# Attention and a routed expert layer in one kernel: two expert tiles ahead of the tile tables, an earlier fill, and the output bias on TensorE

### What does this kernel compute?

```python
def attention(x, Qw, Kw, Vw):                    # x is 1 x 4096 x 256
    Q, K, V = x @ Qw, x @ Kw, x @ Vw
    s = einsum('bqd,bkd->bqk', Q, K) / sqrt(256) + causal_mask
    return einsum('bqk,bkd->bqd', softmax(s), V)

def ffn(x, W_in, b_in, W_gate, b_gate, W1, b1, W2, b2, W_out, b_out):
    t = x @ W_in + b_in                          # 4096 x 256
    probs = softmax(t @ W_gate + b_gate)         # 8 experts
    topv, topi = top_k(probs, 2)                 # two experts for each row, weights scaled to sum 1
    route = zeros.at[rows, topi].set(topv / sum(topv))
    mid = relu(einsum('nd,edh->neh', t, W1) + b1)    # hidden width 1024
    eout = einsum('neh,ehd->ned', mid, W2) + b2
    return einsum('ne,ned->nd', route, eout) @ W_out + b_out

x = x + attention(layernorm(x), ...)
return x + ffn(layernorm(x), ...)
```

### What does the change do?

All three blocks become one. Of the expert that has the most rows after unit 8 (the ninth unit), the first two tiles are taken out of the tables: `choose_star` picks it, its weights are loaded once for both tiles while attention still runs, and the plan gets items that split them (`w1h`, `w2h`, `w1l`, `w2l`) and bring in the first rows (`x0t`, `x0h`, `x0l`). TensorE goes on to tile 0 behind the last unit's routing; VectorE makes the tables, now for 37 tiles, inside tile 0. The routed buffer is filled from the start of the kernel in 17 whole transfers, one for each unit, and a unit's scatter waits for its own. The bias is added by a product of a row of ones with the two parts of `b_out`, accumulated in the same bank of PSUM; the residual rows are no longer changed. Work buffers of the expert stage are kept for the whole kernel, and the last stage reuses some of them. The parts that only move in depth are left out here.

```diff
+    EARLY = 2
+    TT = NTILES - EARLY
+    STAR_U = 8
...
     plan = make_plan(NT)
+    for anchor, item in ((("qk", NT - 1, NCH - 1), ("first_loads",)), (("pv", NT - 1, 4), ("w1h",)),
+                         (("pv", NT - 1, 5), ("w2h", 0)), (("pv", NT - 1, 5), ("x0t",)),
+                         (("pv", NT - 1, 6), ("w2h", 2)), (("pv", NT - 1, 6), ("w1l", 0)),
+                         (("pv", NT - 1, 6), ("x0l",)), (("pv", NT - 1, 6), ("x0h",)),
+                         (("ln2", NH, 2), ("w1l", 1)), (("fT", NH), ("w2l", 0)), (("place", NH, 2), ("w2l", 2))):
+        plan.insert(plan.index(anchor) + 1, item)
...
-                    elif it == ("place", NH - 2, 0):
-                        sp.wait_ge(counted, 1)
-                        for e in range(E):
-                            r = sp.snap(sp.value_load(pad_row[0:1, e:e + 1], min_val=0,
-                                                      max_val=E * REGION - 2 * TS))
-                            sp.dma_start(xs[bass.ds(r, 2 * TS), :].rearrange("(p a) d -> p a d", p=P),
-                                         pad[:].unsqueeze(1).to_broadcast([P, 2 * TS // P, ROW])).then_inc(padded, 16)
...
+            def fill(u):
+                if u >= 2:
+                    sp.wait_ge(padded[u % 2], 16 * (u // 2))
+                sp.dma_start(xs[0:E * REGION, :].rearrange("(e u p a) d -> u p e (a d)", e=E, a=2, p=P)[u],
+                             pad[:].rearrange("p a d -> p (a d)").unsqueeze(1).to_broadcast([P, E, 2 * ROW]))\
+                  .then_inc(padded[u % 2], 16)
...
+            fill(0)
+            fill(1)
...
+                if it[0] == "xT" and it[1] + 2 <= NH:
+                    fill(it[1] + 2)
...
+                elif it[0] == "first_loads":
+                    sp.wait_ge(scores_full, chunk0[NT])
+                    sp.wait_ge(b1_stored, 16)
+                    for t in range(EARLY):
+                        sp.dma_start(xr[t][:], xs[bass.ds(star_r + t * TS, TS), :].rearrange(
+                            "(a q) d -> q a d", q=P)).then_inc(in_x[t], 16)
+                        if t == 0:
+                            sp.dma_start(w1r[1], W1[bass.ds(star_e, 1), :, :].rearrange(
+                                "a (c q) n -> q (a c) n", q=P)).then_inc(in_w1[1], 16)
+                            sp.dma_start(w2r[1], W2[bass.ds(star_e, 1), :, :].rearrange(
+                                "a (c q) n -> q (a c) n", q=P)).then_inc(in_w2[1], 16)
...
-                        if u == NH - 1:
-                            pool.wait_ge(padded, 16 * (E + 1))
+                    pool.wait_ge(padded[u % 2], 16 * (u // 2 + 1))
...
-                for h in range(NH):
-                    xt = xall[:, 2 * h:2 * h + 2, :]
-                    pool.tensor_tensor(xt, xt,
-                                       bo[:].unsqueeze(1).to_broadcast([P, 2, D]), ALU.add).then_inc(xb_done, 1)
...
-                keep_warm(pe, ps_o[0], 22)
...
-                keep_warm(pe, ps_o[0], 12)
-                rows(0, 0, True)
...
+                    if i == NT - 1 and c == NCH - 1:
+                        keep_warm(pe, ps_o[0], 8)
+                elif kind == "x0t":
+                    pe.wait_ge(scores_out, chunk0[NT])
+                    rows(0, 0, True)
...
+                    pe.matmul(ps_y[k % NR][:], ones_row[:], bo[:].rearrange("k t d -> k (t d)"),
+                              start=True, stop=False)
                     for t in range(2):
...
+                             [w[:, c, :] for w in wo], False, t == 1 and c == DC - 1)
...
+                    if s == 0 and h == STAR_U + 1:
+                        choose_star()
...
+            def tile(t, p, head, last, splits=True, tables_here=False, late=False):
+                for q in range(HQ):
...
+                    if splits and q < DC and not late:
+                        split_w1(t, 1 - p, q)
+                if not last:
+                    rows_lo(t + 1)
+                if late:
+                    for c in range(DC):
+                        split_w1(t, 1 - p, c)
+                if splits:
+                    for q in range(HQ):
+                        split_w2(t, 1 - p, q)
+                if tables_here:
+                    make_tables()
...
+            tile(0, 0, True, False, False, True)
+            tile(1, 1, True, False, late=True)
```

More of the change, by code:

```diff
@@ L359, in build_kernel @@
             scattered = sem("scattered")
-            counted = sem("counted")
-            padded = sem("padded")
+            padded = [sem(f"padded{p}") for p in range(2)]
+            pad_tile = sem("pad_tile")
             b1_in = sem("b1_in")
@@ L438, in _ @@
[L438 to L476, removed]
-                        pool.tensor_copy(trow[:, at, :, D], target[:, tiles, :]).then_inc(t_ready, 1)
-                    elif it[0] == "place" and it[2] == 1:
-                        u = it[1]
-                        at, tiles = slots_of(u, NT), tiles_of(u)
-                        pool.wait_ge(slots_ready, u + 1)
-                        if u == NH - 1:
-                            pool.wait_ge(padded, 16 * (E + 1))
-                        pool.wait_ge(t_ready, tiles.stop + u + 1)
-                        for s in range(at.start, at.stop):
-                            for k in range(K2):
-                                pool.indirect_dma_start(
-                                    xs, bass.IndirectOffsetOnAxis(ap=slot[:, tiles.start + s - at.start, k:k + 1],
-                                                                  axis=0),
-                                    trow[:, s, k, :], None, bounds_check=E * REGION - 1).then_inc(scattered, 16)
-                pool.wait_ge(scattered, 16 * K2 * NT)
@@ new lines, in build_kernel @@
+        HQ = HC // 2
+        w1_1 = [sbk(f"w11{k}", [P, DC, F], F32R) for k in "hl"]
+        w2_1 = sbk("w21", [P, HC, 2, D], F32R)
+        w1r = [w1r0, sbk("w1r1", [P, DC, F], F32)[:]]
+        w2r = [w2r0, sbk("w2r1", [P, HC, D], F32)[:]]
+        xr = [sbk(f"xr{p}", [P, 2, ROW], F32) for p in range(2)]
+        b1s = [sbk(f"b1s{p}", [P, HC], F32) for p in range(2)]
+        b2s = [sbk(f"b2s{p}", [P, D], F32) for p in range(2)]
+        xrT = [sbk(f"xrT{k}", [P, DC, TS], F32R) for k in "hl"]
@@ L939, in build_kernel @@
+        mid = sbk("mid", [P, HC, TS], F32)
+        midT = [sbk(f"midT{k}", [P, HC, TS], F32R) for k in "hl"]
+        esb = [sbk(f"esb{p}", [P, 2, D], F32) for p in range(2)]
+        eidx = [sbk(f"eidx{p}", [P, 2], U32) for p in range(2)]
         XG = 8
@@ L942, in build_kernel @@
         wo = [sbk(f"wo{k}", [P, DC, D], F32R) for k in "hl"]
-        bo = sbk("bo", [P, D], F32)
+        bo_raw = sbk("bo_raw", [2, 2, D], F32)
+        bo_hi = sbk("bo_hi", [2, D], F32R)
+        bo = sbk("bo", [2, 2, D], F32R)
+        bo_sign = sbk("bo_sign", [2, 1], F32)
+        bo_sign_i = sbk("bo_sign_i", [2, 1], I32)
+        ones_raw = sbk("ones_raw", [2, P], F32)
+        ones_row = sbk("ones_row", [2, P], F32R)
+        bo_zero = sem("bo_zero")
+        bo_const = sem("bo_const")
         wo_in = sem("wo_in")
@@ L1051, in _ @@
-            @block.gpsimd
-            def _(pool):
-                def store(t, p, head):
-                    if not head:
-                        pool.wait_ge(e_stored[p], 32 * half(t))
-                    pool.wait_ge(in_x[p], 16 * (half(t) + 1))
-                    pool.tensor_copy(eidx[p][:], xr[p][:, :, D]).then_inc(idx_done, 1)
-                    pool.wait_ge(idx_done, t + 1)
-                    pool.wait_ge(e_out, t + 1)
-                    for s in range(2):
-                        pool.indirect_dma_start(
-                            yk, bass.IndirectOffsetOnAxis(ap=eidx[p][:, s:s + 1], axis=0), esb[p][:, s, :], None,
-                            bounds_check=K2 * S - 1, oob_is_err=False).then_inc(e_stored[p], 16)
-                for t in range(NTILES):
-                    store(t, t % 2, t < 2)
@@ L1070, in _ @@
-            @block.scalar
-            def _(act):
-                def split_w1(t, p, c):
-                    if c == 0:
-                        act.wait_ge(in_w1[p], 16 * (half(t) + 1))
-                    nc.scalar.copy(w1[p][0][:, c, :], w1r[p][:, c, :]).then_inc(w1_hi, 1)
-                def split_w2(t, p, q):
-                    if q == 0:
-                        act.wait_ge(in_w2[p], 16 * (half(t) + 1))
-                    nc.scalar.copy(w2[p][:, 2 * q:2 * q + 2, 0, :], w2r[p][:, 2 * q:2 * q + 2, :]).then_inc(w2_hi, 1)
-                def rows_hi(t):
-                    act.wait_ge(xt_full, t + 1)
-                    nc.scalar.copy(xrT[0][:], ps_x[:].rearrange("q (c n) -> q c n", c=DC)).then_inc(xt_hi, 1)
-                def tile(t, p, last):
-                    for q in range(HQ):
-                        if q == 0:
-                            act.wait_ge(in_b[p], 32 * (half(t) + 1))
-                        act.wait_ge(hid_full, t * HQ + (q + 1))
-                        for k in range(2):
```

(247 more changed lines are left out.)

1386 lines of the change are left out of this document (666 added, 720 removed).

### What did one profiled run look like?

One profiled execution on the slowest core, in us unless ns is written; L12 is line 12 of the kernel. 1 busy time (PEld: TensorE's weight loads), 2 busy tenths in 40 slices (PEclk: granted clock), 3 DMA queues, 4 the chain that ended last, 5 costly groups with the idle time before them and its releaser, 6 DMA issues.

```text
span 1099.2 us, 21079 instructions
## 1 busy us (share of the span) xinstructions
PE 1049.6 (95%) x6919; PEld 950.9 (87%) x6919; DVE 900.2 (82%) x2339; ACT 549.7 (50%) x1218; POOL 214.0 (19%) x265
## 2 busy tenths in 40 slices
PE   7999999999999999999669999999999999999948
PEld 7888888888888888888569999999999999999838
DVE  6988887877777777676469999999999999999588
ACT  3434444443444434344326666656656656656234
POOL 1001111110111111011112222223223223222350
PEclk9999999999999999999889999999999999999969
DMA  3212111110111010001976766766776676676657
GB/s 94 77 49 68 58 59 46 57 49 24 59 49 39 25 44 31 29 29 39 173 209 216 251 228 214 245 238 214 232 252 208 218 263 214 219 252 221 185 193 246
DMA packets 118366, 154.37 MB, mean 140 GB/s; under 512 B 14940, under 2 KB 100126, under 8 KB 118304
## 3 DMA queue, kind: packets, MB, share of 16 engines
q1 hardware_dynamic: 111488, 136.76, 39.1%
q0 software_dynamic: 6816, 16.83, 4.3%
HBM read 123.85 MB, written 31.54 MB: 141 GB/s over the span
## 4 chain that ended last, share of the span: by engine, by line
PE 90%; DVE 5%; DMA 1%; ACT 1%; issue 1%; POOL 0%; POOLq 0%; DVEq 0%
PE ps_e L1159 13%; PE ps_o L697 10%; PE ps_h L39 7%; PE ps_h L40 7%; PE ps_h L41 7%; PE ps_e L1161 7%; PE ps_s L39 5%; PE ps_s L41 5%; PE ps_s L40 5%; PE ps_o L699 5%; PE ps_t L682 5%; PE ps_m L39 2%; PE ps_m L41 2%; PE ps_m L40 2%; PE ps_x L1129 2%; PE ps_o L246 1%
## 5 line engine op out<-in xcount | busy, mean ns | idle before, releaser
L1159 PE MATMUL ps_e<-w,midTh 128*128 128x512 f32 x624 | 225.4, 404 | 0.0
L1094 ACT ACTIVATE mid<-ps_h,b1s 128x256 f32<-128x256 f32 x312 | 132.1, 480 | 164.0 <-PE ps_h L41 159.4
L1161 PE MATMUL ps_e<-w,midTl 128*128 128x256 f32 x624 | 175.5, 281 | 0.0
L1062 POOL DMA_INDIRECT expert_rows<-esb,eidx x78 | 103.2, 1323 | 355.0 <-DVE esb L1217 333.6
L1159 PEld LDWEIGHTS ps_e<-w,midTh 128*128 128x128 f32 x624 | 117.4, 188 | 27.2
L534 ACT ACTIVATE scores<-scores,negm 128x512 f32<-128x512 f32 (+2 forms) x144 | 98.8, 687 | 80.6 <-DVE negm L817 80.6
L1161 PEld LDWEIGHTS ps_e<-w,midTl 128*128 128x128 f32 x624 | 118.3, 190 | 0.0
L811 DVE CUSTOM_DVE_ANT_0 scores<-ps_s,causal 128x512 f32<-128x512 f32 (+2 forms) x144 | 92.9, 645 | 26.9 <-PE ps_s L41 17.1
L1201 DVE TENSOR_TENSOR midTl<-mid,midTh 128x512 fp32r<-128x512 f32 x156 | 108.0, 692 | 5.3
L487 POOL DMA_INDIRECT routed_rows<-trow,slot x64 | 62.9, 983 | 236.2 <-DVE slot L897 208.8
L697 PE MATMUL ps_o<-V,PT0h 128*128 128x512 f32 x272 | 103.0, 412 | 1.9 <-DVE PT0l L824 1.8
(11 more groups left out here) (228 smaller groups left out, 2861.4 us busy)
## 6 DMA issues: line engine op xcount, KB each, us to landing
scores<-in_L_ffn_W_dram SPq DMA_DIRECT2D x40, 1024.0 KB, 7.4
w1r<-in_L_ffn_W_dram SPq DMA_DIRECT2D x19, 1024.0 KB, 5.1
w2r<-in_L_ffn_W_dram SPq DMA_DIRECT2D x19, 1024.0 KB, 7.3
xr<-routed_rows SPq DMA_DIRECT2D x39, 257.0 KB, 2.8
yt<-expert_rows SPq DMA_DIRECT2D x16, 512.0 KB, 6.3
b2s<-in_L_ffn_b_dram SPq DMA_DIRECT2D x39, 128.0 KB, 3.0
routed_rows<-pad SPq DMA_DIRECT2D x8, 514.0 KB, 11.2
xn<-in_L_attn_x_dram SPq DMA_DIRECT2D x16, 256.0 KB, 2.9
```

Of the source, the lines that this page charges most:

```text
L1062: pool.indirect_dma_start(yk, bass.IndirectOffsetOnAxis(ap=eidx[p][:, s:s + 1], axis=0), esb[p][:, s, :], None, bounds_check=K2 * S - 1, o ...
L1094: r = nc.scalar.activation(mid[:, h, :], ps_h[q % 2][:, k * TS:(k + 1) * TS], ACT.Relu, bias=b1s[p][:, h:h + 1])
L1159: pe.matmul(ps_e[p][s][:], mh, w2[p][:, h].rearrange("q k d -> q (k d)"), start=(h == 0), stop=False)
L1161: last = pe.matmul(ps_e[p][s][:, 0:D], ml, w2[p][:, h, 0, :], start=False, stop=(h == HC - 1))
```

### How fast was the old version?

| what | value |
|---|---|
| time, median of 3 runs | 1100.6 us (1099.32 to 1101.09) |
| the profiled execution's own time | 1101.04 us |
| its span in the profile | 1099.2 us |
| TensorE (PE) busy | 1049.6 us, 95% |
| VectorE (DVE) busy | 900.2 us, 82% |
| ScalarE (ACT) busy | 549.7 us, 50% |
| GpSimd (POOL) busy | 214.0 us, 19% |
| moved by DMA | 154.37 MB, mean 140 GB/s |

### Did it help?

About level: a run takes 0.33% less time than it did.

The changed kernel takes 1097.3 us (median of 20 runs, 1092.3 to 1100.0) against 1100.4 us before (1099.2 to 1103.5): a ratio of 0.9967, with a 95% interval of 0.9959 to 0.9975. It is faster by 3 us, not by 32. The profiled execution took 1095.5 us, its span is 1093.7 us, 5.5 us under that of before.

The account below looks back on a forecast made before the run. The prediction took two stretches without TensorE work, the seam and the last stage, to hold the end: 8 + 3 + 12 + 13 - 4 = 32 us, giving 1069 us, range 1057 to 1085.

Parts of the forecast that it names:

- The seam between attention and experts: Between attention and the expert stage: gains of 8 us, about 3 us and 12 us from three places where TensorE idles or runs slowly.
- the scatter's wait: Seam: VectorE waits 10.31 us for a scatter behind the routed buffer's fill; moving the fill away returns 8 us.
- the late products at the lower clock: Seam: products after the pause run at half clock, 0.43 us a step against 0.23; about 3 us gained.
- the keep-warm products: Seam: 68 products of 10.07 us bridge routing to experts; two tiles prepared beforehand start near 561.4 instead of 573, 12 us.
- GpSimd's additions hold up VectorE: Last stage: GpSimd's bias additions and VectorE's hold each other up; bias on TensorE cuts the first two from 14, 13 us.
- Sixteen bias products at 0.23 us: Last stage: sixteen wide bias products on TensorE, 0.23 us each, give back the 4 us recovered from slow-clock work.
- 4 us back from the slow clock in the last stage: Last stage: slow-clock work behind the pause may recover 4 us, which the bias products give back.
- 4 us of costs for splits, choice of expert and the fill: Inside attention: early splits and expert choice in VectorE's and ScalarE's order, and a fill of some 36 MB; 4 us lost.
- The slower case that had been named: Attention: the 36 MB fill delays row loads and scatters by 40 us or more, about 1110 us; slower had chance 0.05.
- The expert tiles unchanged: Expert loop: TensorE is busy throughout and the change leaves its 39 tiles alone, so nothing is gained there.

### Why was the prediction wrong?

A gain of 32 us was forecast and 3 us were measured. The main cause: the fills of the routed buffer, moved to the start, held up attention by 12 us or more. The second: the bias product on TensorE cost 9.7 us of the last stage, whose first products had come 12.9 us earlier. With the fills alone queued late the kernel took 1080.7 us, with the bias product alone made 128 rows high 1088.9 us, and with both, and nothing else changed, 1076.2 us.

- **The seam between attention and experts, 8 us for the scatter's wait, 3 for the late products at the lower clock, 12 for the keep-warm products, 23 us in all: nearly right.** Its length fell by 21.2 us, and the three places by 7.2, 1.9 and 12.1. One line was misread: 10.31 us is the time of the scatter's transfer, and VectorE waited 8.1 us for it; the 8 us came out all the same.
- **GpSimd's additions hold up VectorE, 13 us: right.** With the additions of the old kernel cut to one column the longest weighing fell from 13.9 to 0.49 us and the kernel from 1099.5 to 1086.4 us. That the two hold each other up was not so: the additions kept their pace of 1.25 us each. In the trace of the kernel before that weighing starts at 1045.72 us and ends at 1059.6, when the last of the sixteen additions is done (1059.32): it waited through some eleven of them. The Trainium skill, page "SBUF — State Buffer", section "SBUF: two separate sides", says that the port pair which the two engines share is an exclusive lock, which whoever starts first holds for the whole instruction, and counts a VectorE operation with two SBUF inputs against a GpSimd operation that reads SBUF. By that rule the weighing waits for the addition under way; the trace agrees that it waits, but it waited through eleven additions and not one, 13.9 us, and here the measurement decides. The runs show the hold-up, and not the port behind it.
- **Sixteen bias products at 0.23 us, 4 us in all: mis-sized.** The 0.23 us was read from products of 128 rows. This one has 2 rows, and neither its weights nor those behind it were loaded early, under the product ahead: idle gaps of 0.17 and 0.24 us, a step of 2.48 us instead of 1.99. Left out, it saves 9.7 us of the stage; with 128 rows, of which 126 are zero, 7.0 us come back. The Trainium skill, page "TensorE: Matmul & The Clock Gate", section "LDWEIGHTS (loading the stationary operand)", says that a weight load's time goes by its columns and not by its rows; the trace agrees, 0.18 us for 2 rows and 0.19 for 128. The price is not in the load but in its no longer being hidden.
- **4 us back from the slow clock in the last stage: did not come.** The pause before the stage is 13 us shorter, but TensorE still has the keep-warm products and then a gap of 4.1 us, and from the first transposes on the granted clock was 0.50 for 12 us, where it had been for 8.
- **4 us of costs for splits, choice of expert and the fill: the step that failed by most.** The fill was priced as traffic, and as traffic it is nearly free: with the same 36 MB queued behind the loads of each unit attention was 0.3 us from its old time, and the choice of expert was still in it. What costs is to issue it ahead of the first loads. Two fills of 2 MB and 0.26 MB of padding rows for one tile were issued ahead of the third load of input rows; it landed after 11.2 us instead of a median of 3.3, and VectorE waited 5.1 us for it. It waited 4.5 us more for the first rows of the second layer norm, issued at 45 us behind the next fill. TensorE then starved: in the 10 us from 20 us on it was busy for 3.40 us instead of 8.57, and the granted clock fell to 0.78. The slower case that had been named, row loads delayed by the fill, is this mechanism, at 12 to 16 us instead of 40. With the fills late, a load of 128 KB issued right behind one still landed after 8.4 us instead of 2 to 4, but nothing waited for it; how much the crowd of transfers at the start adds to such a delay, no run tells.
- **The expert tiles unchanged: a missed 5 us.** The two early tiles were to cover the tables and the next loads. The tables came at 579 us, 15 us after tile 0 began, and 4.5 MB of loads followed them; ScalarE stood in tile 2 waiting for the weights of tile 3, TensorE waited 2.2 us for it, and products at the lower clock followed. In the three traces in which the clock fell there the tiles took 466.4 to 466.7 us, in three others 463.4 to 465.4. With the tables made ahead of tile 0 this wait was gone from the trace, but the time did not differ beyond its interval, so what it is worth stays open.

With the two main losses mended, 23 of the 32 us came: the tiles still took 5.2 us more than before, and the last stage gained 8.8 us and not 13.

### What carries over to other kernels?

A bulk transfer that can run "whenever the queue is idle" belongs behind the small loads that an engine will wait for, which with the fills spread over attention was worth 16.7 us here: count the megabytes ahead of each load, not the total. A product that is small in rows was not cheap between full-height ones; padding its operands with zeros to 128 rows kept the weight loads hidden, 2.09 us a step instead of 2.48. And a long stretch of GpSimd work on SBUF is worth removing wherever VectorE's first work of a stage falls into it; here it held that work for 13.9 us.

### What did the runs show of the hardware?

A VectorE operation that met back-to-back GpSimd additions was not let in between two of them: it waited 13.9 us, to the end of all. A 2-row product among 128-row ones broke the overlap of weight loads on both sides, 0.39 us a step against the 128-row form. A transfer of 256 KB issued behind 4.4 MB on the same queue landed after 11.2 us, against a median of 3.3 us.
